# Two scan layers: splits and softplus steps moved off VectorE, and the turn of du moved one pair later

## The edit

In layer 1 the two subtractions of the split (96x1024) go from VectorE to GpSimd; the masks that VectorE applied there are now the scale of the ScalarE copies. The rounding step z3 = (z1 + 1) - 1 becomes two ScalarE passes with a drain between, and the max with 0 becomes a ScalarE Relu and a GpSimd addition. In layer 3 the splits were on GpSimd already; there the rounding step moves to two ScalarE passes ahead of the Ln, and the max stays on VectorE. Layer 3 also has a new order on TensorE and ScalarE: the two halves of the projections (bc or out) stood at r = 6 and 7 after the turn of du at r = 5; now they stand at r = 5 and 7, with the turn at r = 6 between them.

```diff
 # layer 1, ScalarE
+                nc.scalar.activation(part[:], rest[0:PARTS * SEL, :], ACT.Identity,
+                                     scale=w[0:PARTS * SEL, L1_AT["below_top"]][:, 0:1]).then_inc(part_ready, 1)
...
                 nc.scalar.activation(z1[:], z1[:], ACT.Exp, scale=-1.0).then_inc(exp_ln, 1)
+                nc.scalar.activation(delta[:, p, :], delta[:, p, :], ACT.Relu)
 
             def soft_log(K):
-                act.wait_ge(exp_ln, 2 * K + 1)
+                act.wait_ge(exp_ln, 3 * K + 1)
+                nc.scalar.activation(z3[:], z1[:], ACT.Identity, bias=1.0)
+                act.drain()
+                nc.scalar.activation(z3[:], z3[:], ACT.Identity, bias=wt("minus_one")).then_inc(exp_ln, 1)
                 nc.scalar.activation(z2[:], z1[:], ACT.Ln, bias=1.0).then_inc(exp_ln, 1)
 # layer 1, GpSimd: split_rest at k = 12, split_last at 15, soft_low at 18 (as before), soft_max at 19
+            def split_rest(K):
+                pool.wait_ge(part_ready, 2 * K + 1)
+                own = rest[0:PARTS * SEL, :]
+                nc.gpsimd.tensor_tensor(own, own, part[:], ALU.subtract).then_inc(rest_ready, 1)
+
+            def split_last(K, p):
+                pool.wait_ge(part_ready, 2 * K + 2)
+                nc.gpsimd.tensor_tensor(stack[:, p, :], rest[0:PARTS * SEL, :], part[:],
+                                        ALU.subtract).then_inc(stack_ready, 1)
+
+            def soft_max(K, p):
+                pool.wait_ge(exp_ln, 3 * K + 3)
+                nc.gpsimd.tensor_tensor(delta[:, p, :], delta[:, p, :], z2[:], ALU.add).then_inc(low_ready, 1)
 # layer 1, VectorE: all four go
-                        if k == 12:
-                            split_rest(K + 1)
-                        if k == 14:
-                            split_last(K + 1, 1 - p)
                         if k == 13:
                             bt_copy(K + 1, 1 - p)
-                        if k == 17:
-                            soft_round(K + 1)
-                        if k == 19:
-                            soft_max(K + 1, 1 - p)
 # layer 3, TensorE
                 def project_bc(K, j):
-                    pe.wait_ge(u_out, 4 * K + 4)
+                    pe.wait_ge(u_out, 4 * K + 3 + j)
...
                     if r == 0 and more:
+                        pe.wait_ge(duT_out, 2 * S + 2)
...
-                    if r == 5 and more:
+                    if r == 5:
+                        if forward(K):
+                            pe.wait_ge(gate_out, 2 * S + 2)
+                        elif n < 4 * NK:
+                            pe.wait_ge(u_out, n + 1)
+                        elif more:
+                            pe.wait_ge(delta_out, 2 * S + 4)
+                    if r == 6 and more:
                         if n < 4 * NK:
                             pe.wait_ge(u_out, n + 2)
                         elif e == 1:
                             pe.wait_ge(bt_ready, K + 2)
                         turn_du(S + 1, 0)
-                        if forward(K):
-                            pe.wait_ge(gate_out, 2 * S + 2)
+                        if e == 0 and K + 1 < NK:
+                            pe.wait_ge(rest_out, 2 * K + 3)
+                        if e == 1 and K:
+                            pe.wait_ge(recon_ready, 2 * K - 1)
                         turn_du(S + 1, 1)
-                    if r in (6, 7) and e == 0 and K + 1 < NK:
-                        if r == 6:
-                            pe.wait_ge(duT_out, 2 * S + 4)
-                        project_bc(K + 1, r - 6)
-                    if r in (6, 7) and e == 1 and K:
-                        if r == 6 and more:
-                            pe.wait_ge(duT_out, 2 * S + 4)
-                        project_out(K - 1, r - 6)
+                    if r == 7 and more:
+                        pe.wait_ge(duT_out, 2 * S + 3)
+                    if r in (5, 7) and e == 0 and K + 1 < NK:
+                        project_bc(K + 1, r // 7)
+                    if r in (5, 7) and e == 1 and K:
+                        project_out(K - 1, r // 7)
 # layer 3, ScalarE (duT_copy follows to r = 6, rest_copy and result_copy to r = 5 and 7)
                 def soft_log(T):
-                    act.wait_ge(exp_ln, 2 * T + 1)
+                    act.wait_ge(exp_ln, 3 * T + 1)
+                    at_least(act, low_ready, T)
+                    at_least(act, delta_ready, T)
+                    nc.scalar.activation(z3[:], z1[:], ACT.Identity, bias=1.0)
+                    act.drain()
+                    nc.scalar.activation(z3[:], z3[:], ACT.Identity, bias=wt("minus_one")).then_inc(exp_ln, 1)
                     nc.scalar.activation(z2[:], z1[:], ACT.Ln, bias=1.0).then_inc(exp_ln, 1)
 # layer 3, VectorE (result follows to r = 5 and 7)
-                        if r == 2:
-                            soft_round(S + 1)
                         if r == 3:
                             soft_max(S + 1)
```

More of the change, by code:

```diff
@@ L424 @@
 L1_WEIGHTS = [("in_w", C), ("bdt_w", DT_AT + R1), ("c_w", S1), ("bt_w", SEL), ("bt_b", SEL), ("dtr_w", C),
-              ("out_w", C), ("ident", C), ("ones", 1), ("A", S1), ("below_top", 2), ("bdt_b", 1), ("c_b", 1),
+              ("out_w", C), ("ident", C), ("ones", 1), ("A", S1), ("below_top", 2), ("minus_one", 1), ("bdt_b", 1), ("c_b", 1),
               ("conv_b", 1), ("gamma", 1), ("beta", 1), ("dtr_b", 1), ("D", 1)]
@@ L491, in scan_layer @@
         delta_mm = sem("delta_mm"); delta_out = sem("delta_out"); exp_ln = sem("exp_ln")
-        soft_steps = sem("soft_steps"); low_ready = sem("low_ready")
+        low_ready = sem("low_ready")
         delta_ready = sem("delta_ready"); du_ready = sem("du_ready"); duT_mm = sem("duT_mm"); duT_out = sem("duT_out")
@@ L751, in split_high @@
                 act.wait_ge(bdt_out, 2 * K + 2)
-                nc.scalar.activation(part[:], rest[0:PARTS * SEL, :], ACT.Copy).then_inc(part_ready, 1)
+                nc.scalar.activation(part[:], rest[0:PARTS * SEL, :], ACT.Identity,
+                                     scale=w[0:PARTS * SEL, L1_AT["below_top"]][:, 0:1]).then_inc(part_ready, 1)
             def split_middle(K):
                 act.wait_ge(rest_ready, K + 1)
-                nc.scalar.activation(part[:], rest[0:PARTS * SEL, :], ACT.Copy).then_inc(part_ready, 1)
+                nc.scalar.activation(part[:], rest[0:PARTS * SEL, :], ACT.Identity,
+                                     scale=w[0:PARTS * SEL, L1_AT["below_top"]][:, 1:2]).then_inc(part_ready, 1)
             def rows_copy(K, j):
@@ L760, in rows_copy @@
                 if j == 0:
-                    at_least(act, low_ready, K)
+                    at_least(act, low_ready, 2 * K)
                 nc.scalar.activation(rows_sb[:, half(j)], prep_ps[0:S1, :], ACT.Identity,
@@ L883, in squares @@
                 nc.gpsimd.tensor_tensor(usq[:], u[:, p, :], u[:, p, :], ALU.mult).then_inc(squared, 1)
+            def split_rest(K):
[9 more added lines that the diff above has]
+                nc.gpsimd.tensor_tensor(delta[:, p, :], delta[:, p, :], z2[:], ALU.add).then_inc(low_ready, 1)
             def soft_low(K):
-                pool.wait_ge(soft_steps, 2 * K + 1)
+                pool.wait_ge(exp_ln, 3 * K + 2)
                 nc.gpsimd.tensor_tensor(z3[:], z1[:], z3[:], ALU.subtract).then_inc(low_ready, 1)
             def soft_sum(K, p):
-                pool.wait_ge(soft_steps, 2 * K + 2)
-                pool.wait_ge(low_ready, K + 1)
+                pool.wait_ge(low_ready, 2 * K + 2)
                 nc.gpsimd.tensor_tensor(delta[:, p, :], delta[:, p, :], z3[:], ALU.add).then_inc(delta_ready, 1)
@@ L910, in _ @@
             squares(0, 0)
+            split_rest(0)
+            split_last(0, 0)
             soft_low(0)
+            soft_max(0, 0)
             soft_sum(0, 0)
@@ L924, in _ @@
                             squares(K + 1, 1 - p)
+                        if k == 12:
+                            split_rest(K + 1)
+                        if k == 15:
+                            split_last(K + 1, 1 - p)
                         if k == 18:
                             soft_low(K + 1)
+                        if k == 19:
+                            soft_max(K + 1, 1 - p)
                         if k == 20:
@@ L953, in scale_u @@
                                                op1=ALU.mult).then_inc(u_scaled, 1)
[L955 to L966, removed]
             def bt_copy(K, p):
@@ L972, in bt_copy @@
                                         ALU.add).then_inc(bt_ready, 1)
[L974 to L981, removed]
             def gate_conv(K, j):
@@ L1041, in _ @@
                                     conv_raw[:, 0:C].unsqueeze(1).broadcast_to([128, 9, C]), ALU.mult).then_inc(taps_ready, 1)
-            split_rest(0)
-            split_last(0, 0)
             bt_copy(0, 0)
-            soft_round(0)
-            soft_max(0, 0)
             even_input(0, 0)
@@ L1250 @@
```

(38 more changed lines are left out.)

## The computation

```python
# layer 1 (layer 3: the same form, d_inner 256, 16 states, and y * silu(z) before Wout, run forward and flipped)
dtbc = u @ W_dt + b_dt
dt_raw, B_ssm, C_ssm = dtbc[..., :r], dtbc[..., r:r + n], dtbc[..., r + n:]
delta = jax.nn.softplus(dt_raw @ W_dtr + b_dtr)
deltaA = jnp.exp(delta[..., None] * A[None, None])
dBu = delta[..., None] * B_ssm[:, :, None, :] * u[..., None]
_, h = jax.lax.associative_scan(_scan_comb, (deltaA, dBu), axis=1)     # h = deltaA * h_before + dBu
y = jnp.einsum('bldn,bln->bld', h, C_ssm) + u * D_param
```

## Where the time went without the edit

| | before |
|---|---|
| profiled execution | 11141.17 us, span 11139.1 us |
| measured time | 11139.65 us |
| busy over the span | PE 94%, DVE 79%, ACT 71%, POOL 52% |
| layer 1, from its first to its last B broadcast | 2990 to 6166 us |
| layer 3, the same | 7237 to 11043 us |
| 500 us inside layer 1 (3700 to 4200) | PE 473.06, DVE 496.21, ACT 406.40, POOL 406.95 us busy |
| 1000 us inside layer 3 (8000 to 9000, forward) | PE 929.33, DVE 885.50, ACT 851.79, POOL 815.53 us busy |
| 1000 us inside layer 3 (10000 to 11000, backward) | PE 892.83, DVE 904.96, ACT 773.71, POOL 829.18 us busy |
| one ScalarE pass over 128x1024 f32 in SBUF (L1646, 64 of them) | 1041 ns each |
| GpSimd tensor_tensor, L1751 and L1755 (96x1024), L1760 (128x1024) | 2.15, 2.15 and 2.34 us at one place in layer 3 |
| VectorE's wait for TensorE before add_y (L1836), 62 of them | 131.2 us |

### One profiled run, no edit

One profiled execution on the slowest core, in us unless ns is written; L12 is line 12 of the kernel. 1 busy time (PEld: TensorE's weight loads), 2 busy tenths in 40 slices (PEclk: granted clock), 3 DMA queues, 4 the chain that ended last, 5 costly groups with the idle time before them and its releaser, 6 DMA issues. The chain is left out here.

```text
span 11139.1 us, 128149 instructions
## 1 busy us (share of the span) xinstructions
PE 10416.8 (94%) x41860; PEld 5841.7 (52%) x41860; DVE 8778.3 (79%) x8226; ACT 7929.4 (71%) x14477; POOL 5817.0 (52%) x2580
## 2 busy tenths in 40 slices
PE   9999999999899999999999999999999999899896
PEld 6767767677544444444444445444444444444442
DVE  6848848668599999999999212188888888998997
ACT  5636636556488888888888554588888887777775
POOL 0000000000288788887888100088888888888885
PEclk9999989989899999999999999999999999999998
DMA  1000000000145445444545000044444444454455
GB/s 39 0 0 0 0 1 0 0 0 0 51 168 172 170 171 170 170 172 168 171 170 176 27 8 15 28 154 158 158 162 158 156 164 159 160 169 159 160 169 205
DMA packets 325678, 1207.41 MB, mean 108 GB/s; under 512 B 36624, under 2 KB 36752, under 8 KB 321552
## 3 DMA queue, kind: packets, MB, share of 16 engines
q1 hardware_dynamic: 325232, 1201.95, 31.7%
HBM read 1145.18 MB, written 56.62 MB: 108 GB/s over the span
## 5 line engine op out<-in xcount | busy, mean ns | idle before, releaser
L1786 POOL TENSOR_TENSOR l_ring<-l_ring 128x1024 f32<-128x1024 f32 x1024 | 2429.0, 2394 | 609.6 <-DVE l_ring L1868 608.2
L907 POOL TENSOR_TENSOR l_hc<-l_h,l_hc 128x1024 f32<-128x1024 f32 x1024 | 2412.8, 2378 | 613.2 <-DVE l_h L1018 612.6
L1868 DVE TENSOR_TENSOR_SCAN l_ring<-l_ring,l_carry,l_ps 128x1024 f32<-128x1024 f32 x960 | 2200.5, 2332 | 7.1 <-PE l_ps L1496 5.9
L1506 PE MATMUL l_ps<-l_ring,w_sb 128*128 128x512 f32 x4096 | 1983.5, 607 | 86.7 <-POOL l_ring L1786 55.1
L663 PE MATMUL l_ps<-l_hc,w_sb 128*128 128x512 f32 x4096 | 1946.1, 597 | 32.5 <-POOL l_hc L907 26.9
L1018 DVE TENSOR_TENSOR_SCAN l_h<-l_decay,l_carry,l_ps 128x1024 f32<-128x1024 f32 x768 | 1759.7, 2333 | 3.5
L114 POOL COPY l_qm<-l_q 128x128 f32 x128 | 82.4, 646 | 2733.3 <-PE l_ps L175 2335.0
L798 ACT ACTIVATE l_decay<-l_delta,w_sb 128x1024 f32<-128x1024 f32 x1024 | 1161.7, 1139 | 289.0 <-DVE l_h L1018 287.7
L1663 ACT ACTIVATE l_ring<-l_delta,w_sb 128x1024 f32<-128x1024 f32 x1024 | 1164.5, 1139 | 190.6 <-DVE l_ring L1868 189.5
L1676 ACT ACTIVATE l_xt<-l_duT,l_BT 128x128 f32<-128x128 f32 x4096 | 1246.0, 388 | 0.0
L811 ACT ACTIVATE l_xt<-l_duT,l_BT 128x128 f32<-128x128 f32 x4096 | 1246.0, 387 | 0.0
(11 more groups left out here) (229 smaller groups left out, 14741.4 us busy)
## 6 DMA issues: line engine op xcount, KB each, us to landing
l_hc<-l_rows_dram SPq DMA_DIRECT2D x1024, 512.0 KB, 3.7
l_ring<-l_rows_dram SPq DMA_DIRECT2D x1024, 512.0 KB, 3.7
l_gate_dram<-l_gate SPq DMA_DIRECT2D x32, 512.0 KB, 5.3
l_recon_dram<-l_recon SPq DMA_DIRECT2D x32, 512.0 KB, 5.3
l_gate<-l_gate_dram SPq DMA_DIRECT2D x32, 512.0 KB, 5.4
l_xw<-x_dram SPq DMA_DIRECT2D x30, 513.5 KB, 5.1
x_dram<-x SPq DMA_DIRECT2D x16, 512.0 KB, 2.6
l_loaded<-l_recon_dram SPq DMA_DIRECT2D x16, 512.0 KB, 5.1
```

Source lines behind the costliest of these rows:

```text
L907: nc.gpsimd.tensor_tensor(hc[:, unit % CS, :], h[:, unit % HS, :], hc[:, unit % CS, :], ALU.mult).then_inc(hc_done, 1)
L1506: ins = nc.tensor.matmul(y_sum[:, half(j)], ident, hc[:, unit % CS, half(j)], start=q == 0, stop=q == S3 - 1)
L1786: nc.gpsimd.tensor_tensor(hc[:, unit % CS, :], h[:, unit % HS, :], hc[:, unit % CS, :], ALU.mult).then_inc(hc_done, 1)
L1868: nc.vector.tensor_tensor_scan(h[:, unit % HS, order], decay[:, unit % DS, order], x_now[:, order], before, ALU.mult, ALU.add).then_inc(sc ...
```

## Measured

The edit saved 2.7% of the run time.

The changed kernel takes 10843.4 us, median of 4 runs (10840.31 to 10844.72), against 11140.89 us for the kernel before in the same runs. The ratio is 0.9733 with a 95% interval of 0.9719 to 0.9748, so 297.5 us are gone. The profiled execution took 10844.72 us.

The account below looks back on a forecast made before the run. VectorE was taken to bound layer 1, VectorE and TensorE by turns layer 3. 110 + 130 + 95 = 335 us off 11139.65 gave 10805 us, range 10730 to 10900 us.

Parts of the forecast that it names:

- 110 us in layer 1: Layer 1: four instructions per chunk leave VectorE, 121 us over 15 steady chunks; 110 us taken, as GpSimd's products may lag.
- 130 us for the rounding step in layer 3: Layer 3, r = 2: rounding costs VectorE 193.5 us over 64 stages; 2 us per stage gained, the pair becoming TensorE-bound.
- 95 us for turning du one pair later: Layer 3: the later turn removes most of TensorE's 150.7 us wait for du; about two thirds reaches VectorE.
- The way to a slower kernel: ScalarE's added passes delay layer 3's inputs, GpSimd's burst stalls layer 1's scans; near 11170 us, chance of slower 0.02.

## Review

### Why the forecast total was near, and its terms were not

The forecast was 335 us of gain in three terms: 110 us in layer 1, 130 us for the rounding step in layer 3, 95 us for turning du one pair later. The gain was 297.5 us, and the terms measured 75, 37 and 178 us (7 us are not in any of them alone). The range of 10730 to 10900 us held 10843 us because two terms were too large, by 35 and 93 us, and one too small, by 83 us. That these nearly cancelled is luck.

**The main cause is that TensorE no longer waits for du.** The forecast had the mechanism and missed the size: it took two thirds of TensorE's 150.7 us as felt by VectorE. With the turn put back at r = 5 the kernel took 11021.6 us, 178.2 us more; with it there but transposing u, which is ready early, in place of du, it took 10863.5 us. So 158 us of the 178 are the wait with what follows from it, and 20 us the crowding of loaded pairs. The error was to discount the wait because TensorE is not always the limit. At this place the broadcast that VectorE needs next stands behind the turn in TensorE's queue, so a 2.7 us wait arrived whole (in one such pair VectorE sat 3.9 us). Behind it came two pairs with a projection piece, 7.3 and 6.5 us long in the even forward stages of that run against 5.73 us of VectorE's own work in a pair, so the delay couldn't be made up.

A part of the 158 us is TensorE's clock, for which the forecast had no term. Right behind a 2.7 us wait for du the granted clock stood at 0.50 for 3.2 us, the lower of its two levels (1.2 and 2.4 GHz), and the two broadcast matmuls took 1.06 us in place of 0.60 us. With the turn at r = 5 the mean granted clock from 8000 to 9000 us was 0.97, with u turned there and no wait 1.00, and over the whole program TensorE was busy 72 us longer with the wait for the same 41860 matmuls. The kernel before stood at 0.98 in this stretch, the changed kernel at 1.00. How much of it VectorE felt, beside the wait itself, was not tried apart.

**The rounding step in layer 3: the direction held, the size was 3.5 times too large.** The forecast let 130 of the 193.5 us arrive and gave 64 us back to TensorE. With the step put back on VectorE the kernel took 10880.3 us, 36.9 us more. Of the 191 us that the step took there, 71 us came back as VectorE's wait for the B broadcast (86.1 to 156.9 us), close to what the forecast allowed, and 70 us came back in the max step (156.5 to 226.8 us), where the forecast had nothing; 13 us are not traced. The step's 3.02 us were mostly a wait for GpSimd, and this wait moved on. Its instances took 0.68 to 1.02 us where the GpSimd instruction beside them was at or near its end or gave way, and 2.9, 4.3 or 5.2 us where they waited for one or two of its instructions. The step's own work, 64 times the 0.68 us of its shortest instances, is 44 us (an estimate), not far from the 36.9 us that were gained. In the kernel before, a stage of the backward half, VectorE and GpSimd by start time, with TensorE's sum between:

```profile
9470.10 4.66 POOL L1786 TENSOR_TENSOR l_ring<-l_ring 128x1024 f32<-128x1024 f32 x2
...
9470.14 5.18 DVE L1823 TENSOR_SCALAR l_z<-l_z 128x1024 f32<-128x1024 f32 x1
...
9472.51 1.98 PE L1506 MATMUL l_ps<-l_ring,w_sb 128*128 128x512 f32 x4 [1.10 <-POOL l_ring L1786]
...
9475.24 4.57 DVE L1868 TENSOR_TENSOR_SCAN l_ring<-l_ring,l_carry,l_ps 128x1024 f32<-128x1024 f32 x2
...
9477.72 4.68 POOL L1786 TENSOR_TENSOR l_ring<-l_ring 128x1024 f32<-128x1024 f32 x2
...
9480.97 2.51 DVE L1828 SCALAR_TENSOR_TENSOR l_delta<-l_delta,l_z 128x1024 f32<-128x1024 f32 x1
```

The rounding step (L1823) begins as GpSimd begins two products and ends 0.56 us after them; the max step (L1828) takes 2.51 us. In the kernel after, a stage of the same kind by start time, with TensorE's sum between:

```profile
9485.91 2.36 POOL L1786 TENSOR_TENSOR l_yg<-l_yg,l_gate 128x1024 f32<-128x1024 f32 x1
...
9488.24 2.12 POOL L1756 TENSOR_TENSOR l_rest<-l_rest,l_part 96x1024 f32<-96x1024 f32 x1
...
9490.34 4.67 POOL L1791 TENSOR_TENSOR l_ring<-l_ring 128x1024 f32<-128x1024 f32 x2
9490.36 4.58 DVE L1869 TENSOR_TENSOR_SCAN l_ring<-l_ring,l_carry,l_ps 128x1024 f32<-128x1024 f32 x2
...
9492.74 1.98 PE L1500 MATMUL l_ps<-l_ring,w_sb 128*128 128x512 f32 x4 [1.11 <-POOL l_ring L1791]
...
9494.98 2.34 POOL L1765 TENSOR_TENSOR l_z<-l_z 128x1024 f32<-128x1024 f32 x1
...
9496.92 1.23 DVE L1853 TENSOR_TENSOR l_ps<-l_du,l_ps 128x1024 f32<-128x1024 f32 x1 [1.98 <-PE l_ps L1480]
9497.28 4.66 POOL L1791 TENSOR_TENSOR l_ring<-l_ring 128x1024 f32<-128x1024 f32 x2
9498.05 0.21 DVE L1877 COPY l_carry<-l_ring 128x1 f32<-128x1 f32 x2
9498.18 4.85 DVE L1829 SCALAR_TENSOR_TENSOR l_delta<-l_delta,l_z 128x1024 f32<-128x1024 f32 x1
```

The scans of r = 3, which stood behind the rounding step, now start at once (9490.36), and GpSimd has no break from the gating to the products of r = 3 (9497.28). VectorE pays twice. It waits 1.98 us for the broadcast, as TensorE's sum ahead of it waited 1.11 us for a late product. TensorE's wait is not new: it stands in the kernel before as well (1.10 us), where VectorE was still in its long rounding step and did not feel it, and over the layer TensorE's sums waited 76.1 us for products with the rounding on VectorE and 74.7 us with it moved. Then the max step (L1829) stays until the next two products are done, 4.85 us in place of 2.51 us. With the gating and one subtraction of GpSimd cut from 1024 to 8 columns, that work left out, the kernel took 10711.9 us, 131.5 us less than the changed kernel. The max step gave back 79.3 us and the wait for the broadcast 49.2 us, and the mean length of the pair r = 3 in the odd stages shrank from 11.75 us (forward) and 12.60 us (backward) to 8.56 and 9.25 us. So both places where the rounding's gain went hang on how closely GpSimd's work stands there. What the same cut would give the kernel with the rounding on VectorE was not tried, so the 131.5 us are not the price of the move alone.

The Trainium skill, "SBUF — State Buffer", section "SBUF: two separate sides", says that VectorE and GpSimd share one pair of ports as an exclusive lock, held for the whole instruction while the other side is fully blocked, and that a VectorE instruction contends when it runs in a two-port mode or, against a GpSimd instruction that reads SBUF, when it has two inputs in SBUF. The trace agrees: the rounding and the max step end 0.55 and 1.08 us (medians) behind the end of a GpSimd instruction, while the scans and the multiply, each with an input in PSUM, stay between 2.31 and 2.35 us and between 1.20 and 1.23 us throughout layer 3.

**Layer 1: 75 us against 110.** VectorE was the limit there, as the forecast said, and 8.1 us per chunk left it. With layer 1 put back alone the kernel took 10918.4 us, 75.0 us more. What came back was larger than the 11 us allowed for, some 46 us of the 121. VectorE's wait for the broadcast rose from 16.5 to 51.4 us, and single pairs at and behind the new GpSimd steps grew by 0.1 to 0.8 us. With three of GpSimd's steps there (both subtractions and du) cut from 1024 to 8 columns the kernel took 10818.3 us, 25 us less than the changed kernel, so about half of it is GpSimd's lag: products that come late hold up TensorE's sums, and with them the broadcast. The forecast had seen this lag and priced it too low; where the other 20 us went stays open. Its 6.9 us per chunk of added GpSimd work is 6.6 us by its own rows (2.15 + 2.15 + 2.34), which its sum does not use.

**The way to a slower kernel did not open.** ScalarE got 158 us more work, and VectorE's one wait for it in layer 3's softplus is 11.5 us before the max step, once, at the start of the layer, where the rounding and the max step had waited 8.6 us together before. Decays and odd inputs did not come late: VectorE's scans waited 0.9 us in all in the main group of layer 3.

### What to carry to other kernels

Before an instruction is taken off the limiting engine, look at how its single instances are spread: a step that takes 0.68 us in some places and 5.2 us in others is mostly a wait, and if its cause, here GpSimd in an unbroken run, stays, the next VectorE step of the same kind pays it. Count a wait in a shared queue at full price when what the limiting engine needs next stands behind it and no light pair follows in which to catch up, and look at the granted clock behind it; moving it by one pair, with independent work put in its place, was worth 178 us here. And an engine at 80% busy can still be late: look at the stretch where its side jobs stand close together.

### What the runs showed of the hardware that was not expected

A VectorE step that meets two GpSimd instructions standing back to back gets in between them in some places and not in others, from the same position. In the kernel after, the max step began about 0.9 us behind the start of GpSimd's first product in 45 stages. In 31 of them it waited for both products and took some 4.9 us, and the products kept their 2.35 us. In 14 it got in after the first and took 2.5 us, and the second product took 3.3 us, so GpSimd paid. A stage of the second kind, VectorE and GpSimd by start time:

```profile
9440.72 5.65 POOL L1791 TENSOR_TENSOR l_ring<-l_ring 128x1024 f32<-128x1024 f32 x2
...
9441.63 2.52 DVE L1829 SCALAR_TENSOR_TENSOR l_delta<-l_delta,l_z 128x1024 f32<-128x1024 f32 x1
```

What decides between the two stayed open. With no GpSimd instruction beside it the rounding step took 0.69 us (two instances at the start of layer 3 in the kernel before). The max step (max and add, 128x1024 f32) never ran quite alone; its shortest instances, 1.30 us, are in the run with the lighter GpSimd, each begun 0.2 us before the end of a product.

A short wait cost TensorE more than its length here. In the kernel with the turn put back at r = 5, behind a wait of 2.73 us for du with the engine idle, the granted clock was 0.50 from 7804.6 to 7807.8 us, and matmuls that took 0.60 and 1.88 us two pairs later took 1.06 and 2.54 us.
